# Attention stage of a graph network: flag for repeated edges worked out inside the stage, narrower waits, and row numbers of block 0 handed over head by head

**Profiler page.** One profiled execution on the slowest core, in us unless ns is written; L12 is line 12 of the kernel. 1 busy time (PEld: TensorE's weight loads), 2 busy tenths in 40 slices (PEclk: granted clock), 3 DMA queues, 4 the chain that ended last, 5 costly groups with the idle time before them and its releaser, 6 DMA issues. The chain is left out here.

```text
span 2703.1 us, 39515 instructions
## 1 busy us (share of the span) xinstructions
PE 2115.5 (78%) x8265; PEld 838.9 (31%) x8266; DVE 1749.5 (65%) x3558; ACT 837.8 (31%) x1578; POOL 840.7 (31%) x944
## 2 busy tenths in 40 slices
PE   4988877746988968778778777778773778998998
PEld 1333333313444641112112111112111334544454
DVE  4877777745895558988988889889881332341112
ACT  0122334431000115555545555555541111221000
POOL 1001111110000004777777777777773000000000
PEclk9999999978998985555555555555556889998999
DMA  1222222213121210111011111111113222221110
GB/s 41 81 78 77 75 75 74 72 41 132 48 78 56 68 46 9 16 20 20 16 20 19 17 19 18 18 20 18 18 20 85 66 67 91 63 69 56 52 35 24
DMA packets 204781, 129.56 MB, mean 48 GB/s; under 512 B 34200, under 2 KB 203898, under 8 KB 204744
## 3 DMA queue, kind: packets, MB, share of 16 engines
q1 hardware_dynamic: 176008, 114.32, 14.3%
q0 software_dynamic: 28736, 14.77, 3.6%
HBM read 95.68 MB, written 33.32 MB: 48 GB/s over the span
## 5 line engine op out<-in xcount | busy, mean ns | idle before, releaser
L1374 POOL DMA_INDIRECT g_parts<-heads,at_rowno x800 | 766.6, 958 | 284.1 <-issue 255.2
L1421 PE MATMUL at_s_ps<-at_none,at_identb 128*128 128x448 bf16 x700 | 375.3, 536 | 229.9 <-ACT g_parts L1460 131.5
L817 PE MATMUL g_agg<-g_AT,g_parts 128*128 (+1 forms) x2625 | 523.2, 360 | 40.6 <-PEq L882 37.4
L1422 PE MATMUL at_s_ps<-at_ajp,at_pick 12*128 12x448 bf16 x700 | 373.9, 534 | 0.0
L817 PEld LDWEIGHTS g_agg<-g_AT,g_parts 128*128 128x128 bf16 x2625 | 258.9, 99 | 296.1 <-PEq L882 39.2
L367 PE MATMUL bd_cnt_ps<-bd_hot_hd,bd_hot_lo 128*128 128x512 bf16 x586 | 226.4, 391 | 97.2 <-DVE bd_hot_hd L342 79.5
L342 DVE TENSOR_SCALAR bd_hot_hd<-bd_codes,bd_shifts,gi_places 128x800 bf16<-128x800 int16 x586 | 282.5, 482 | 0.0
L341 DVE TENSOR_SCALAR bd_hot_lo<-bd_low,gi_lows 128x128 bf16<-128x128 int16 x586 | 147.7, 252 | 143.4 <-issue 105.6
L1460 ACT COPY at_S<-at_s_ps 128x448 f32<-128x448 f32 x350 | 181.5, 532 | 169.8 <-PE at_s_ps L1422 119.1
L1421 PEld LDWEIGHTS at_s_ps<-at_none,at_identb 128*128 128x128 bf16 x700 | 73.8, 105 | 481.1 <-ACT g_parts L1460 231.1
L1460 ACT COPY g_parts<-at_s_ps 128x448 f32<-128x448 f32 x350 | 180.9, 531 | 129.6 <-PE at_s_ps L1422 122.1
(11 more groups left out here) (337 smaller groups left out, 2217.6 us busy)
## 6 DMA issues: line engine op xcount, KB each, us to landing
bd_ring<-in_edge_attr SPq DMA_DIRECT2D x293, 128.0 KB, 2.1
g_parts<-heads,at_rowno POOLq DMA_INDIRECT x800, 2.4
g_parts<-ptab SPq DMA_DIRECT2D x12, 672.0 KB, 5.7
ptab<-g_stage SPq DMA_DIRECT2D x14, 336.0 KB, 2.9
c_inv<-inv SPq DMA_DIRECT2D x14, 224.0 KB, 2.6
c_xT<-xT SPq DMA_DIRECT2D x14, 224.0 KB, 2.6
g_meT<-meT SPq DMA_DIRECT2D x14, 224.0 KB, 2.5
g_ind<-ind SPq DMA_DIRECT2D x14, 224.0 KB, 2.5
```

The lines of the kernel that those rows point to most:

```text
L817: ins = nc.tensor.matmul(out, d["parts"][:, k, part, :], d["AT"][:, k, bass.ds(c * CH, CH)], start=(k == 0 and part == 0), stop=(k == KB - ...
L1374: nc.gpsimd.indirect_dma_start(G[:, k, :], None, heads, bass.IndirectOffsetOnAxis(ap=rowno[:, k:k + 1], axis=0)).then_inc(q[f"gath{half}"] ...
L1421: nc.tensor.matmul(s_ps[n % SIDES][:, 0:CH], identb[:], none[:, cols], start=True, stop=False)
L1422: nc.tensor.matmul(s_ps[n % SIDES][:, 0:CH], pick[:, h, :], ajp[:, cols], start=False, stop=True).then_inc(q["smm"], 1)
```

**Old kernel.**

| | before |
|---|---|
| median of 3 runs | 2706.62 us |
| profiled execution, own time | 2705.04 us |
| its span | 2703.1 us |
| PE / PEld busy | 2115.5 / 838.9 us (78% / 31%) |
| DVE busy | 1749.5 us (65%) |
| ACT busy | 837.8 us (31%) |
| POOL busy | 840.7 us (31%) |
| gathers, L1374 | 800 of 958 ns, 766.6 us busy; idle before them 284.1 us, of it issue 255.2 |
| VectorE's wait for the gathers, L1661 | 115.0 us in 24 waits |
| mean granted TensorE clock | 0.783 |
| us from issue to landing, medians of the page's DMA groups of 100 KB and over, without the 672 KB one | 2.1 to 2.9 |

**Task.**

```python
loops = jnp.arange(N); ei = concat([edge_index, stack([loops, loops])], axis=1)
row, col = ei[0], ei[1]
e = einsum('ehc,hc->eh', h[row], a_i) + einsum('ehc,hc->eh', h[col], a_j)
e = leaky_relu(e, 0.2)
mask = vmap(topk_mask_1h)(e, row, 8)          # the 8 largest of each row and head
e = where(mask, e, -inf)
ez = exp(e - segment_max(e, row)[row])
alpha = ez / segment_sum(ez, row)[row]
out = elu(segment_sum(alpha[:, :, None] * h[col], row).reshape(N, H * C))
x = layernorm(x + out)
```

**Patch.** The stage `phase_many` goes; VectorE works the flag out at the start of attention, TensorE turns the column, and the sync engine stores it while the stage runs. VectorE reads the flag back just before its first use, in block 0's weights. The constant `one` is made first and has a semaphore of its own; the neighbour scores' loads (`ajp`) are counted apart from the load of `score`. ScalarE's first mask waits for `one` alone, TensorE for the constants and `ajp`, and ScalarE's first eviction for the constants and `score`. In block 0, VectorE makes row numbers after each head instead of after each second head, and GpSimd's gathers of block 0 stand ahead of the loop and wait head by head.

```diff
-def phase_many(nc, d):
-
-
-    with ExitStack() as ctx:
-        m = Mem(nc, ctx, "ma")
-        eighth, first, most = (m.sb(n, [P, 1]) for n in ("eighth", "first", "most"))
-        v = m.sem("steps")
-        vector, tensor, sync = to_flag(nc, m, d, "many", most, 1)
-        block = ctx.enter_context(nc.Block())
-
-        @block.vector
-        def _(dve):
-            nc.vector.tensor_reduce(eighth[:], d["more"][:, :, TOPK - 1], AX.X, ALU.max).then_inc(v, 1)
-            nc.vector.tensor_reduce(first[:], d["more"][:, :, 0], AX.X, ALU.max).then_inc(v, 1)
-            dve.wait_ge(v, 2)
-            vector(dve, nc.vector.scalar_tensor_tensor(out=most[:], in0=first[:], scalar=-2047.0, in1=eighth[:],
-                                                       op0=ALU.add, op1=ALU.max))
-
-        @block.tensor
-        def _(pe):
-            tensor(pe)
-
-        @block.sync
-        def _(sp):
-            sync(sp)
...
+        flag = m.sb("flag", [1, 1], I32)
...
             c = q["cst"]
+            nc.gpsimd.memset(one[:], 1.0).then_inc(q["one_r"], 1)
...
-            nc.gpsimd.memset(one[:], 1.0).then_inc(c, 1)
...
-            pool.wait_ge(c, 10)
+            pool.wait_ge(c, 9)
...
-            pool.wait_ge(c, 14)
+            pool.wait_ge(c, 13)
 
             def gather(i):
 
                 for half in range(2):
-                    pool.wait_ge(q[f"rowr{half}"], i + 1)
+                    pool.wait_ge(q[f"rowr{half}"], i)
                     pool.wait_ge(q[f"aw{half}"], i)
                     waited(pool, q["past_pool"])
                     for k in range(half * K // 2, (half + 1) * K // 2):
                         nc.gpsimd.indirect_dma_start(G[:, k, :], None, heads, bass.IndirectOffsetOnAxis(
                             ap=rowno[:, k:k + 1], axis=0)).then_inc(q[f"gath{half}"], 16)
 
-            with pool.Fori(0, KB) as i:
+            for h in range(HEADS):
+                pool.wait_ge(q["rowq"], h + 1)
+                for k in range(h * TOPK, (h + 1) * TOPK):
+                    nc.gpsimd.indirect_dma_start(G[:, k, :], None, heads, bass.IndirectOffsetOnAxis(
+                        ap=rowno[:, k:k + 1], axis=0)).then_inc(q[f"gath{h // 2}"], 16)
+            with pool.Fori(1, KB) as i:
                 gather(i)
 
         @block.sync
         def _(sp):
             for h in range(HEADS):
-                sp.dma_start(ajp[3 * h:3 * h + 3, :], d["aj"][:, h, :]).then_inc(q["in_"], 16)
+                sp.dma_start(ajp[3 * h:3 * h + 3, :], d["aj"][:, h, :]).then_inc(q["aj_in"], 16)
             sp.dma_start(score[:], d["score"].rearrange("(i p) f -> p i f", p=P)).then_inc(q["in_"], 16)
             sp.dma_start(xb[:], d["xn"][0:P, :]).then_inc(q["x_in"], 16)
+            sp.wait_ge(q["flag_r"], 1)
+            sp.dma_start(d["many"], flag[:]).then_inc(q["flag_out"], 16)
...
             pe.sem_inc(q["sev"], SIDES)
-            pe.wait_ge(q["cst"], 14)
-            pe.wait_ge(q["in_"], 16 * (HEADS + 1))
+            pe.wait_ge(q["most"], 1)
+            nc.tensor.transpose(t_ps[0:1, 0:P], xt[:, 2:3], d["ident"][:]).then_inc(q["most_turned"], 1)
+            pe.wait_ge(q["cst"], 13)
+            pe.wait_ge(q["aj_in"], 16 * HEADS)
...
-            act.wait_ge(q["in_"], 16 * (HEADS + 1))
-            act.wait_ge(q["cst"], 14)
...
+            act.wait_ge(q["one_r"], 1)
             no_edges(0, False)
+            act.wait_ge(q["cst"], 13)
+            act.wait_ge(q["in_"], 16)
             evacuate(0, 0)
...
             dve.sem_inc(q["mi"], 2)
-            dve.wait_ge(q["cst"], 14)
+            nc.vector.tensor_reduce(xt[:, 0:1], d["more"][:, :, TOPK - 1], AX.X, ALU.max).then_inc(q["most_v"], 1)
+            nc.vector.tensor_reduce(xt[:, 1:2], d["more"][:, :, 0], AX.X, ALU.max).then_inc(q["most_v"], 1)
+            dve.wait_ge(q["most_v"], 2)
+            nc.vector.scalar_tensor_tensor(out=xt[:, 2:3], in0=xt[:, 1:2], scalar=-2047.0, in1=xt[:, 0:1],
+                                           op0=ALU.add, op1=ALU.max).then_inc(q["most"], 1)
+            dve.wait_ge(q["most_turned"], 1)
+            nc.vector.tensor_reduce(rest[0:1, 0:1], t_ps[0:1, 0:P], AX.X, ALU.max).then_inc(q["most_v"], 1)
+            dve.wait_ge(q["most_v"], 3)
+            nc.vector.tensor_scalar(flag[:], rest[0:1, 0:1], 1.0, None, ALU.is_ge).then_inc(q["flag_r"], 1)
+            dve.wait_ge(q["cst"], 13)
             nc.vector.tensor_scalar(own[:], own[:], float(N - 1), float(-OWN), ALU.min, ALU.add).then_inc(q["v"], 1)
-            dve.wait_ge(q["in_"], 16 * (HEADS + 1))
-            many = flagged(nc, dve, d, "many")
+            dve.wait_ge(q["in_"], 16)
+            many = []
             STEPS = 21
 
...
+            def first_rows(h):
+
+                V = nc.vector
+                part = slice(h * TOPK, (h + 1) * TOPK)
+                dve.wait_ge(q["mi"], h + 3)
+                V.tensor_copy(idxf[:, part], idx[:, part]).then_inc(q["rowq_v"], 1)
+                V.tensor_scalar(isown[:, part], idx[:, part], float(OWN), None, ALU.is_equal).then_inc(q["rowq_v"], 1)
+                V.tensor_copy(topc[:, part], top[:, part]).then_inc(q["rowq_v"], 1)
+                dve.wait_ge(q["rowq_v"], 4 * h + 3)
+                V.scalar_tensor_tensor(out=node[:, part], in0=isown[:, part], scalar=own[:, 0:1], in1=idxf[:, part],
+                                       op0=ALU.mult, op1=ALU.add).then_inc(q["rowq_v"], 1)
+                dve.wait_ge(q["rowq_v"], 4 * h + 4)
+                V.scalar_tensor_tensor(out=rowno[:, part], in0=node[:, part], scalar=float(HEADS), in1=headno[:, part],
+                                       op0=ALU.mult, op1=ALU.add).then_inc(q["rowq"], 1)
+                if h == HEADS - 1:
+                    dve.sem_inc(q["t"], 8)
 
             def recount(i):
...
-                with dve.If(many == 1):
+                if not many:
+                    dve.wait_ge(q["flag_out"], 16)
+                    many.append(flagged(nc, dve, d, "many"))
+                with dve.If(many[0] == 1):
                     recount(i)
 
...
                 places(i, 0)
+                if before is None:
+                    first_rows(0)
                 if before is not None:
                     shares(before, 1)
                 if old is not None:
@@ -1721,7 +1736,7 @@
                     residual(old, 2)
                 places(i, 1)
                 if before is None:
-                    row_numbers(i, 0)
+                    first_rows(1)
                 if before is not None:
                     shares(before, 3)
                 if old is not None:
@@ -1733,6 +1748,8 @@
                 if old is not None:
                     normalize(old, 0)
                 places(i, 2)
+                if before is None:
+                    first_rows(2)
                 if old is not None:
                     normalize(old, 1)
                 greatest(i, 3)
@@ -1741,9 +1758,11 @@
                 places(i, 3)
                 if old is not None:
                     split_lo(old)
-                if before is not None:
+                if before is None:
+                    first_rows(3)
+                else:
                     combine(before, 1)
-                row_numbers(i, 1)
+                    row_numbers(i, 1)
                 weights(i)
 
...
-            phase_many(nc, d)
```

More of the change, by code:

```diff
@@ L1329, in phase_attention @@
         stage = m.sb("stage", [P, 3, D], BF16)
+        flag = m.sb("flag", [1, 1], I32)
         s_ps = [m.ps(f"s_ps{i}", [P, 512]) for i in range(SIDES)]
         t_ps = m.ps("t_ps", [P, 512])
-        names = ("acc", "cst", "past", "past_sp", "past_pool", "in_", "nmr", "smm", "sev", "mx", "mi", "v", "own_in", "t", "relr", "exr", "rowr0", "rowr1", "gath0", "gath1", "aw0", "aw1", "or_", "negr", "ex2r",
+        names = ("most", "most_turned", "most_v", "flag_r", "flag_out", "one_r", "aj_in", "rowq", "rowq_v", "acc", "cst", "past", "past_sp", "past_pool", "in_", "nmr", "smm", "sev", "mx", "mi", "v", "own_in", "t", "relr", "exr", "rowr0", "rowr1", "gath0", "gath1", "aw0", "aw1", "or_", "negr", "ex2r",
                  "x_in", "yr", "bn", "mvr", "sdr", "rsr", "xnr", "tr", "xtr", "hi", "r", "mid", "lo", "xt_out", "p_out")
@@ L1360, in _ @@
                                     pattern=[[-3, HEADS], [0, P]], channel_multiplier=1).then_inc(c, 1)
-            pool.wait_ge(c, 13)
+            pool.wait_ge(c, 12)
             nc.gpsimd.affine_select(out=pick[:], in_=pick[:], compare_op=ALU.is_ge, fill=0.0, base=2,
```

**After the run.** The kernel needs nearly the same time, 0.27% less.

The kernel takes 2700.97 us (median of 12 runs, 2695.4 to 2703.69) against 2706.8 us before (12 runs, 2704.68 to 2710.64). The ratio over all runs is 0.9973, with a 95% interval from 0.9964 to 0.9982. That is 7.3 us less, as the means also have it; the medians differ by 5.8 us.

A forecast was written before the change was run, and what follows sets the result against it. GpSimd's gathers were taken to pace attention, with block 1's row numbers releasing them: 7.9 us earlier search less 3.7 us added work, first gather 1078.4 to 1071.6, gaining 6.8 us. Predicted 2699.5 us, range 2696 to 2703.5.

The forecast's parts named there:

- a gain of 6.8 us: Gathers from block 1 on: first one released at 1071.6 instead of 1078.4, so 6.8 us earlier.
- Half of the early start is given back: GpSimd before block 1: block 0's gathers start about 15 us earlier, then GpSimd idles some 8 us.
- only block 1's row numbers count: Block 1's first gather: released by VectorE's row numbers, which come at 1070.6; block 0's gain does not move attention's end.
- 3.7 us from the flag's stage: Attention's start: without the flag's own stage, loads start about 3.7 us earlier.
- 4.2 from the waits: ScalarE's first eviction: comes 5.1 instead of 9.3 us after the first load, as the mask no longer waits for the scores.
- the flag's read in block 0's weights: VectorE in block 0: added flag read, estimated at 2 us from DMA landings of 2.1 to 2.9 us.
- the smaller groups: VectorE in block 0: row numbers in four groups instead of two, 0.85 us twice over, adding 1.7 us.
- The gap between row numbers and gather: Block 1's start: a released gather starts 0.97 us after VectorE's row numbers.
- Later blocks keep that gain: Attention after block 1: the 6.8 us stay, as VectorE is again ahead of GpSimd by block 2.
- the gathers follow one another without a pause: GpSimd in attention: once begun, gathers run back to back, 0.94 us and 0.30 of issue each.
- The rest only shifts: Rest of the program: it only shifts.
- The feared fall of the clock: Stages behind attention: TensorE's clock recovers worse, 2% of 640 us costing 13 us, ending near 2713; slower overall: 0.04.

**Why the prediction was right.**

The forecast was 2699.5 us with a gain of 6.8 us (2706.62 less 6.8 is 2699.8; no term accounts for the 0.3). The kernel took 2700.97 us, and by the ratio of 0.9973 (0.9964 to 0.9982) 7.3 us less than before; in seven further runs the ratio was 0.9972. The range of 2696 to 2703.5 held it.

**The main cause.** GpSimd issues one indirect gather every 1.25 us from block 1's first to the end of attention, and that chain sets attention's length: in eight traces of seven kernels it lasted 980.7 to 983.5 us. The change brought block 1's first gather 8.5 us forward (69.9 instead of 78.4 us after the last store of the stage before), nearly all by starting VectorE's first search 8.0 us earlier. Without the flag's own stage the loads start 3.7 us earlier, and the mask no longer waits for them, but runs while they land. With the first mask and the first matmul made to wait for all loads and constants again, and nothing else, the gather came 4.5 us later and the ratio rose to 0.9993 (0.9984 to 1.0002). With the flag's own stage alone put back, it came 3.2 us later and the ratio was 0.9980 (0.9971 to 0.9989).

**Half of the early start is given back.** The prediction said that block 0's gathers would start 15 us earlier, that GpSimd would then idle some 8 us, and that only block 1's row numbers count. Measured: 15.3 us earlier, a gap of 7.02 us. With block 0's row numbers handed to GpSimd in two halves again and the rest as changed, the ratio was 0.9977 (0.9968 to 0.9986), and block 1's first gather stood at 70.0 instead of 69.9 us; with the handover head by head as the only change to the kernel before, the ratio was 0.9995 (0.9986 to 1.0004). So the most visible effect in the trace, 7 us of earlier gathers, was worth 0.2 us on top of the other two parts. That only the row numbers count holds for the changed kernel, but not for every variant. In the kernel before and in the one with halves, block 1's first gather waited for GpSimd's own 40 us of gathers for block 0, and VectorE had the row numbers over 3 us before. That in the changed kernel VectorE's order of work held the gathers back was shown by moving block 0's first combine ahead of one 3.42 us search: gap 3.81 us, block 1's first gather at 66.6, ratio 0.9955 (0.9942 to 0.9969).

**The start.** 3.7 us from the flag's stage and 4.2 from the waits were forecast, 7.9 in sum. Measured 3.66 at the first load and 8.0 at the first MAX8. At block 1's first gather they do not simply add up: taken back one at a time they are worth 3.2 and 4.5 us, and between the kernel that has only the handover (76.8) and the changed one (69.9) lie 6.9.

**The term that was mis-sized** is the flag's read in block 0's weights. In all, 3.7 us of additional work for VectorE were forecast: 1.7 for the smaller groups and 2 for the read. From the first MAX8 to block 1's row numbers VectorE took 52.6 us before and 54.8 after, 2.2 more. The groups were sized rightly: block 0's last row numbers came 1.8 us later, counted from the first MAX8. The idle time that holds the read was 0.81 us, where 0.26 stood without it: 0.55 us instead of 2. Behind it 0.2 us were made up. With the handover in halves, where the read is the only addition on that stretch, it took 52.7 us, 0.1 more than before, because an idle time of 0.32 us in block 0, which both the kernel before and the changed one show, was missing from it. A read of 4 bytes into a register had been priced like the landing of a bulk transfer (2.1 to 2.9 us), for which no row spoke. Mainly for this, block 1's first gather gained 8.5 us where 6.8 were forecast. The gap between row numbers and gather was 0.84 us where 0.97 had been taken.

**Later blocks keep that gain** held only in part, and that brought the total back to the forecast by luck. In two executions of the changed kernel, 8.5 us of gain at block 1 were 7.2 and 7.3 at block 4, and 6.1 and 7.4 at the last gather. About 1 us of it went in one pause of GpSimd ahead of the gather at 1175.61: 2.97 us, and 1.94 ahead of the same gather before. The prediction said that the gathers follow one another without a pause; in every trace there were seven pauses of 1.8 to 3.1 us, one in 112 gathers. Across the kernels, the time followed the last gather: 4.9 us earlier at it with the flag's stage put back (5.4 by the ratio), 2.5 with the waits put back (1.9), 10.8 with the combine moved (12.2).

**The rest only shifts** held for the mean of the runs, but not within one: the first profiled execution of the changed kernel lost 2.9 us behind attention, where TensorE's granted clock was 0.67 for 10 us and 0.91 in a second execution of the same kernel. Its span is only 1.8 us under that of before. The feared fall of the clock over the whole remainder did not come; the mean granted clock behind attention was 0.92 against 0.93.

What stays open: how much of the 3.2 us of the flag's stage arrives at the end, and why GpSimd pauses. With the stage put back, the middles of two ratios lie 1.9 us apart, and each is uncertain by 2.4 us. No run tells what releases GpSimd after a pause, or why the first pause lasts 2.9 to 3.1 us in some kernels and 1.9 to 2.0 in the others.

**What to carry to other kernels.**

Find the engine that hardly waits for others again after some point, and follow back what releases it at that point: only that release is worth moving. An earlier start of the work before it turns into idle time, however good it looks in the trace; here 15 us became 8.5, and the step that made the last 7 of the 15 was worth 0.2 us. When such a step frees one engine, another sets the place: here VectorE, and moving one of its searches then gave 3.2 us more. And split a wait for "everything loaded" by what each reader reads: here it was worth 4.5 us at block 1's first gather, where removing a whole stage was worth 3.2.

**What the runs showed of the hardware.**

- Reading a one-word flag from DRAM into VectorE's register, behind a store that had long landed, lengthened the idle time ahead of the next VectorE instruction from 0.26 to 0.81 us, less than the landings of 2.1 us and more of the bulk transfers. The Trainium skill ("Runtime: NRT & Kernel Launch", section "Instruction fetch mechanics") puts a register load at about 200 ns; the 0.55 us here hold the load and what is around it, and the trace has no row for the load alone.
- A gather of 128 rows on GpSimd was issued every 1.25 us in every kernel (0.94 us busy and 0.30 idle, single ones up to 1.47 us busy), and landed 2.4 us after its issue (median, 2.2 to 3.5). The Trainium skill ("DMA: Bandwidth & Descriptors", section "Anatomy of one DMA — SWDGE (gpsimd) path") gives a fixed cost of about 2.0 us for one such transfer; the landing measured here is 0.4 us longer. What paced attention was the issue, not the landing.
- Ahead of the 114th gather, and of every 112th from there on, GpSimd stood idle for 1.8 to 3.1 us in all eight traces, seven times in 800 gathers. Their cause is not shown.
- The same kernel in two executions had TensorE's granted clock at 0.67 and at 0.91 in the same 10 us at the start of the GRU stage, behind a stretch of 10 us with under 2 us of matmuls. VectorE's third product of that stage stood 99.2 us behind the stage's first load in the execution with the lower clock and 96.6 us in the other: 2.6 us, more than a third of the change's whole effect.
